# Second attention of a small vision tower: scores on 64 rows each, context matmuls that read three times their columns, and unread matmuls between them

### Which function is being tuned?

```python
q = rope((src @ Wq.T).reshape(B, S, 8, 16)); k = rope(...); v = ...
scores = einsum('bqhd,bkhd->bhqk', q, k) * scale          # 8 heads of 16 features, 65 x 65 each
attn = softmax(scores, axis=-1)
ctx = einsum('bhqk,bkhd->bqhd', attn, v).reshape(B, S, D)
x = layernorm(src + ctx @ Wo.T) ...
```

### Which lines change?

The scores' product of each half of the heads reads 64 of the 128 rows instead of all 128, whose other 64 hold zeros in the masked keys. The context's product of each head reads its 17 value columns three times and writes 51 columns; the next head's product overwrites the second and third copies. A matmul of 512 bfloat16 columns whose result nobody reads stands ahead of the transposes in each step, three ahead of the first scores and four ahead of the first transposes.

```diff
+        def keep_streaming(pe, bank, n):
+            for k in range(n):
+                pe.matmul(B[:, bank, :], L["identb"][:, :], L["identb"][:, :].unsqueeze(1).to_broadcast([P, 4, P]),
+                          start=True, stop=True)
...
             def at_scores(i, u):
                 pe.wait_ge(sem("at_operands"), i * 2 + 2)
                 for b in range(2):
-                    last = pe.matmul(B[0:SEQ, 2 * u + b, 0:4 * SEQ], qb[:, u, :],
-                                     km[:, u, 4 * b:4 * b + 4, :].rearrange("p h n -> p (h n)"), start=True, stop=True)
+                    r = slice(4 * b * HD, 4 * (b + 1) * HD)
+                    last = pe.matmul(B[0:SEQ, 2 * u + b, 0:4 * SEQ], qb[r, u, :],
+                                     km[r, u, 4 * b:4 * b + 4, :].rearrange("p h n -> p (h n)"), start=True, stop=True)
...
                 for hh in range(HEADS):
-                    last = pe.matmul(B[0:SEQ, 6, hh * (HD + 1):(hh + 1) * (HD + 1)], pt[:, u, hh, :],
-                                     vaug[:, bass.ds(i, 1), hh, :].rearrange("p i d -> p (i d)"),
+                    last = pe.matmul(B[0:SEQ, 6, hh * (HD + 1):(hh + 3) * (HD + 1)], pt[:, u, hh, :],
+                                     vaug[:, bass.ds(i, 1), hh, :].to_broadcast([SEQ, 3, HD + 1]),
                                      start=True, stop=True)
...
                 at_scores(i + 1, 1 - u)
                 at_cturn(i - 2, u)
                 at_context(i - 1, 1 - u)
+                keep_streaming(pe, 4, 1)
                 at_turn(i, u)
 
             pe.wait_ge(sem("rot_parts"), 8)
+            keep_streaming(pe, 0, 3)
             at_scores(0, 0)
             at_scores(1, 1)
             pe.wait_ge(sem("at_vaug"), 4)
             pe.wait_ge(sem("vaug_ones"), 1)
+            keep_streaming(pe, 4, 4)
             at_turn(0, 0)
```

More of the change, by code:

```diff
@@ L1176, in pk_up @@
                 last.then_inc(sem("pk_out"), 1)
[L1178 to L1183, removed]
             def qkv(hf, k):
@@ L1247, in _ @@
             pk_up(NT - 2)
-            keep_streaming(4, 10)
+            keep_streaming(pe, 4, 10)
             pk_scatter(NT - 1, 0, GROUPS // 2)
```

### What did one profiled run look like?

The page is one execution under the profiler, slowest core; times in us unless marked ns, Lnnn a source line. Parts: engine busy times, 40 slices in busy tenths (PEclk is TensorE's granted clock), DMA queues, the critical chain, the costliest instruction groups (busy, mean ns, idle before and its releaser), DMA issues.

```text
span 541.3 us, 9957 instructions
## 1 busy us (share of the span) xinstructions
PE 394.8 (73%) x2923; PEld 338.6 (63%) x2923; DVE 387.0 (71%) x2236; ACT 261.9 (48%) x643; POOL 109.6 (20%) x139
## 2 busy tenths in 40 slices
PE   2988988999031848383838367698899898878875
PEld 2767876888021737373737357587788776666764
DVE  3974345738899999999999999933567550854553
ACT  4235333848328484848484835510355453543552
POOL 0100000010020404040404040000745100005774
PEclk9999979968655585656575757586999889995999
DMA  8700000000000000000000000004000000032221
GB/s 265 283 2 1 2 0 1 1 2 0 1 1 2 1 1 1 1 1 0 0 0 0 0 1 1 2 1 155 1 0 0 1 1 0 2 80 58 59 63 18
DMA packets 8030, 13.67 MB, mean 25 GB/s; under 512 B 2798, under 2 KB 5802, under 8 KB 7609
## 3 DMA queue, kind: packets, MB, share of 16 engines
q1 hardware_dynamic: 6713, 10.58, 5.8%
q0 software_dynamic: 1280, 2.64, 2.0%
HBM read 11.61 MB, written 2.11 MB: 25 GB/s over the span
## 4 chain that ended last, share of the span: by engine, by line
DVE 46%; PE 37%; issue 7%; DMA 4%; ACT 2%; POOL 2%; SPq 0%; POOLq 0%; DVEq 0%; ACTq 0%
PE PS L394 7%; DVE arena L1653 5%; DVE pk_iu L1667 4%; DVE pk_iu L1652 4%; DVE arena L1693 3%; DVE pk_raw L1660 3%; PE PS L1298 3%; DVE pk_raw L1644 3%; PE PS L1284 2%; DVE pk_cc L1716 2%; DMA arena<-scratch_dram,jfrom 2%; DVE arena L1701 2%; PE PS L1174 2%; DVE pk_c L1760 2%; DVE pk_c L1750 2%
## 5 line engine op out<-in xcount | busy, mean ns | idle before, releaser
L1160 PE MATMUL PS<-arena 128*128 128x48 bf16 x520 | 54.3, 284 | 60.9 <-ACT arena L777 60.9
L1160 PEld LDWEIGHTS PS<-arena 128*128 128x128 bf16 x520 | 52.7, 150 | 64.7 <-ACT arena L777 64.2
L1174 PE MATMUL PS<-wg,in_up 128*128 128x128 f32 (+1 forms) x192 | 46.2, 412 | 5.3 <-POOL wg L542 5.3
L1174 PEld LDWEIGHTS PS<-wg,in_up 128*128 128x128 f32 x192 | 40.4, 234 | 11.1 <-POOL wg L542 8.1
L394 PE MATMUL PS<-inv,in_back 128*128 128x130 f32 x288 | 39.2, 292 | 9.3 <-DVE inv L450 5.8
L394 PEld LDWEIGHTS PS<-inv,in_back 128*128 128x128 f32 x288 | 36.1, 201 | 12.0 <-DVE inv L450 7.2
L773 ACT ACTIVATE arena<-eb,in_cols 128x256 bf16<-128x256 bf16 (+1 forms) x100 | 41.1, 498 | 1.9 <-DVE eb L1685 1.9
L1112 PE MATMUL PS<-kbd,qt 128*128 128x256 f32 x64 | 28.3, 617 | 9.9 <-ACT qt L680 9.9
L777 ACT ACTIVATE arena<-arena 128x256 bf16<-128x256 bf16 (+1 forms) x100 | 31.9, 405 | 0.3
L429 ACT ACTIVATE sq<-PS 128x260 f32<-128x260 f32 x24 | 9.2, 386 | 46.6 <-PE PS L403 46.0
L603 POOL DMA_INDIRECT arena<-scratch_dram,jfrom x16 | 17.4, 1086 | 70.4 <-DVE gparts L2037 65.8
(11 more groups left out here) (302 smaller groups left out, 999.9 us busy)
## 6 DMA issues: line engine op xcount, KB each, us to landing
in_mw<-in_mw_dram SPq DMA_DIRECT2D x1, 2576.0 KB
arena<-in_mw_dram SPq DMA_DIRECT2D x1, 2048.0 KB, 7.8
arena<-in_pat_dram SPq DMA_DIRECT2D x1, 1024.0 KB, 6.7
scratch_dram<-arena SPq DMA_DIRECT2D x2, 416.0 KB
arena<-in_tokw_dram SPq DMA_DIRECT2D x1, 512.0 KB, 4.0
in_w<-in_w_dram SPq DMA_DIRECT2D x2, 256.0 KB, 3.9
in_uvw<-in_uvw_dram SPq DMA_DIRECT2D x1, 320.0 KB
in_qkv<-in_qkv_dram SPq DMA_DIRECT2D x1, 320.0 KB, 3.6
```

The lines of the kernel that those rows point to most:

```text
L1160: last = pe.matmul(B[:, 4 + g // (n // 4), at:at + 48], bt(n)[:, k, :, :, g].rearrange("p j b -> p (j b)"), aw(n)[:, :, :, k, :].rearrange ...
L1174: last = pe.matmul(B[:, bank, 0:QUAD * n], L["up"][:, a, :], wg[:, :, 0:n, a, q], start=(a == 0 and q == 0), stop=(a == EA - 1 and q == PA ...
```

### How fast was the old version?

| | before |
|---|---|
| median of three runs | 539.83 us |
| the profiled execution: its own time | 543.16 us |
| its span | 541.3 us |
| TensorE (PE) busy, over the span | 394.8 us (73%) |
| VectorE (DVE) busy | 387.0 us (71%) |
| ScalarE (ACT) busy | 261.9 us (48%) |
| GpSimd (POOL) busy | 109.6 us (20%) |
| mean granted TensorE clock | 0.793 |

### Faster or slower?

The kernel now needs 0.75% more time.

The changed kernel takes 544.8 us (median of 20 runs) where the kernel before takes 539.25 us (median of 20 on the same chips). The ratio is 1.0075, with a 95% interval from 1.005 to 1.0099: about 4.0 us slower (2.7 to 5.3 us). Here and in the experiments the medians are of all executions, while the ratio leaves out disturbed ones (here those of 563 us and more, 3 of 20 before and 6 of 20 after), so it need not be the ratio of the two medians.

A forecast was written before the change was run, and what follows sets the result against it. The prediction took TensorE to bound the attention loop. Scores' gain and unread matmuls came to about +0.2 us, the clock behind the loop gave back 2.9 us: 539.8 + 0.2 - 2.9 = 537.1 us, range 534.5 to 541.0 us.

The forecast's parts named there:

- the price of an unread matmul: In and ahead of the loop: 0.23 us each; thirteen on the path cost 3.0 us, three ahead of the first scores 0.7 us.
- the free wide context: In the loop's context: 51 columns instead of 17 should cost nothing more, as columns do not set the pace there.
- the gain of the half-row scores: In the loop's scores: records of the two halves overlap, 0.90 becomes 0.67 us, 3.5 us less over 16 images.
- the clock behind the loop: Behind the loop: more streaming keeps the clock high instead of 0.50, giving back 2.9 us; likeliest, somewhat over even odds.
- The way to the slower side: Whole kernel: halves of rows do not overlap and the clock falls all the same, 3.7 us added, about 543.5 us.

### Why was the prediction wrong?

**The main cause.** The kernel became about 4.0 us slower because the unread matmuls stand on the path that sets the length of a step, and nothing pays for them: with the unread matmuls alone the kernel took 544.23 us against 539.59, ratio 1.0078, as much as the whole change with 1.0075. One costs 0.22 us in each of 13 steps, 2.9 us, and the three ahead of the first scores cost 0.65 us. The half-row scores, which were to pay for them, bring nothing in the loop: with the scores back on all rows, and all else of the change kept, twelve steps take 2.685 us in the mean, and with half rows 2.684 us.

**The sum in the trace.** From the value projections to the rescaling behind the attention the kernel took 4.63 us longer. Ahead of the loop it is +0.65 us for three unread matmuls, -0.28 us for the first scores (0.89 to 0.61 us) and -0.21 us from there to the context of image 1. The 13 steps from there to the context of image 14 take 34.64 instead of 31.71 us, +2.93 us; that is the price of their 13 unread matmuls. Behind the loop, where the low clock lies longer, +1.96 us (the context of image 14 1.06 to 1.20 us, the last transposes 0.53 to 0.92, the last context 1.96 to 2.01, the output products 3.52 to 3.81, the layer norm's first products 0.45 to 1.54), and one copy of VectorE less in the chain gives 0.44 us back. The sum is 4.6 us.

**What held, the price of an unread matmul.** The prediction took 0.23 us from ten such matmuls in another stage; they took 0.22 us.

**What held, the free wide context.** The prediction said that 51 columns instead of 17 cost nothing, since the transposes with 65 columns take as long per record. With the wide context alone the kernel took 539.86 us against 539.59, and a step 2.47 us instead of 2.46.

**What failed, the gain of the half-row scores.** The prediction called the loop bound by TensorE, with context, transposes and scores back to back, let the second record of one half overlap the first of the other, and so took 0.22 us off a step, 3.5 us in all. The overlap is there, and even larger: the scores' part of the chain fell from 0.90 to 0.59 us. The step that failed is that it put the scores on the path that sets the length of a step. The context has to wait for ScalarE, which copies the transposed weights out of PSUM, and the scores and the small transpose run beside that copy. The timeline shows the copy (`ACT`), and the weight loads (`PEld`) of the small transpose and of the context, in the kernel before:

```profile
405.21 0.60 ACT L871 ACTIVATE arena<-PS 65x520 f32<-65x520 f32 x1 [1.22 <-PE PS L1291]
405.69 0.14 PEld L1306 LDWEIGHTS PS<-in_ident,cn 65*128 65x128 f32 x1
405.94 1.09 PEld L1298 LDWEIGHTS PS<-arena 65*65 65x65 f32 x16
```

in the changed kernel:

```profile
401.77 0.60 ACT L878 ACTIVATE arena<-PS 65x520 f32<-65x520 f32 x1 [1.43 <-PE PS L1292]
402.25 0.14 PEld L1307 LDWEIGHTS PS<-in_ident,cn 65*128 65x128 f32 x1 [0.39 <-issue]
402.51 1.14 PEld L1299 LDWEIGHTS PS<-arena 65*65 65x65 f32 x16
402.51 1.26 PE L1299 MATMUL PS<-arena 65*65 x16
```

and in the changed kernel with its scores back on all rows:

```profile
399.36 0.60 ACT L878 ACTIVATE arena<-PS 65x520 f32<-65x520 f32 x1 [1.41 <-PE PS L1291]
400.09 1.15 PEld L1298 LDWEIGHTS PS<-arena 65*65 65x65 f32 x16
400.10 1.27 PE L1298 MATMUL PS<-arena 65*65 x16
```

The copy begins 0.04 us after the last transpose and takes 0.60 us, and the context's first weight load begins 0.13 us after the copy's end. In the steps of the loop at full clock these 0.13 us are the same whatever the scores take: in 10 of the 12 copies of the kernel before (the others have 0.14 and 0.15 us), in 11 of 12 of the changed kernel, and in 11 of 12 with scores on all rows. (In the last step with an unread matmul, which the program has behind its loop, they are 0.05 to 0.08 us.) So a step is the stretch from the context's first weight load to the last transpose, and then 0.04 + 0.60 + 0.13 = 0.77 us of waiting for the copy. An unread matmul, between context and transposes, lengthens the first part and is paid in full; scores made shorter only leave TensorE waiting sooner. The context itself did not grow: its matmuls took 1.26 us with half rows and 1.27 us with all rows. The chain gives it 1.20 us where it gives 1.03 to 1.11 us, mostly 1.05, with all rows, and the small transpose 0.21 instead of 0.06 us, because the scores ahead of them ended earlier, and it shows no wait because the profile counts TensorE as busy with the small transpose meanwhile. In the kernel before, the copy already came last, by little: in one of the 12 steps TensorE's own work did. No run made the copy itself shorter.

The weight load of the small transpose began 0.39 us after the last one of the half-row scores had ended, and with all rows 0.08 us. The Trainium skill, in TensorEngine Tiling (Array Packing), section Tiling Modes (Key Properties), says that a change of the tiling mode, other than a change of tile, drains TensorE. The trace fits that with these 0.39 us, though no run tells such a drain from the plain end of the scores. It does not decide the length of the step, since the context waited for the copy longer.

**What failed, the clock behind the loop.** The prediction took as likeliest that more streaming keeps the clock at 1.00 behind the loop and gives 2.9 us back. It fell to 0.50 at 427.4 us instead of 429.9 us and was low for 10.2 instead of 6.8 us, and the stretch behind the loop took 1.5 us longer instead. It fell in this place with the wide context alone and with the unread matmuls alone too. Why the stretch is longer is open: it was 10.2 us with the unread matmuls alone (427.2 to 437.5 us), and 6.8 us with scores on all rows and all else of the change (427.8 to 434.6 us), so no part of the change goes with it throughout.

**What was missed, the clock in the loop.** The prediction took 1.00 there for granted. With half-row scores alone the clock fell to 0.50 ahead of the loop and stayed there, a step took 4.01 us, and the kernel 559.72 us against 539.59. With half rows and unread matmuls but a narrow context the clock fell in the second step (566.54 us against 539.07); with half rows and a wide context but no unread matmul in the steps it fell halfway in the traced execution (549.97 us against 539.07). With half rows and both other parts, the whole change, it stayed at 1.00 through the loop of the traced execution. With half rows and the first half's product issued twice, so that the scores streamed at least as long as on full rows, the kernel took 576.01 us against 541.81, and the clock was low from the first step on. A shorter streaming time of the scores is therefore not the reason, at least not by itself. What remains is that they work on half of the array, that the packed products count for less in some other way, or that TensorE loads no weights for 0.39 us of each step; the runs do not tell these apart. The Trainium skill, in TensorE: Matmul & The Clock Gate, section HAM oscillation — how this bites in real kernels, names idle gaps between matmuls as what drops the clock. Here it also fell where the profile shows no gap between matmuls: the window from 406 to 408 us, in which it fell without the unread matmul of each step, shows TensorE busy for 2.00 of 2.00 us. The profile models the ends of matmuls, so short waits like the one for the copy do not show in that figure.

**The way to the slower side.** The prediction priced it at 543.5 us, if the halves did not overlap and the clock fell. The measured ratio on 539.83 us is 543.9 us, but that this lies so near is luck: the halves did overlap, their gain was never on the path, and the low clock lay longer behind the loop than before.

### What carries over to other kernels?

Before a piece of work is priced at what it takes in the chain, see what the next piece waits for: the chain showed the scores back to back with TensorE's other work, and a copy on ScalarE that ran beside them and ended last made 0.31 us of shorter scores worth nothing. A matmul added to hold the clock is paid in full when it stands on the path that sets the step, so first look in the trace whether the clock is low there at all; here it was already 1.00. And check the granted clock with each part of such a change alone: half-row products shortened the scores by a third and, alone, cost 20 us by the clock.

### What did the runs show of the hardware?

- Two products on rows 0 to 63 and 64 to 127, of two records each, took 0.59 us in the chain instead of 0.90 us.
- A full-array weight load behind them began 0.39 us after their last weight load, and 0.08 us behind products on all rows.
- A context that waited for ScalarE's copy began its first weight load 0.13 us after the copy's end, in nearly every step of the loop at full clock, beside scores on half rows as beside scores on all rows.
- TensorE's granted clock fell from 1.00 to 0.50 and stayed low for the rest of the loop (some 50 us with half rows alone) although the profile shows TensorE busy for 5.00 of 5.00 us. Once low, a loop in which the profile shows no gap did not bring it back.
- Reading 51 instead of 17 columns in a context matmul cost nothing measurable (ratio 0.9998) and, beside half-row scores and unread matmuls, decided whether the clock held in the traced executions: 544.8 us with it, 566.54 us without it.
- At the low clock a step took 4.01 us with half rows, 1.63 times as long as the 2.46 us of full rows at the full clock and not twice.
